# A second layer-norm preparation rewritten: two chained norms computed as one, batches turned as they come

### What is the reference?

```python
def _layernorm(x, axis=-1, eps=1e-05):
    m = jnp.mean(x, axis=axis, keepdims=True)
    v = jnp.var(x, axis=axis, keepdims=True)
    return (x - m) / jnp.sqrt(v + eps)

def _L1_xattn_ref(Q, K, V, Wq, Wk, Wv, Wo, pre_g, pre_b, ln_g, ln_b):
    ...
    Qn = _layernorm(Q, pre_g, pre_b)      # (x - mu) * rsqrt(var + EPS) * g + b
    Kn = _layernorm(K, pre_g, pre_b)
    q = (Qn @ Wq).reshape(B, Lq, H, HD)
    k = (Kn @ Wk).reshape(B, Lk, H, HD)
    v = (V @ Wv).reshape(B, Lk, H, HD)
    scores = jnp.clip(jnp.einsum('bqhd,bkhd->bhqk', q, k) / TEMP, -10000.0, 10000.0)
    ...

x = x + _L0_xattn_ref(_layernorm(x), ctx_1024, mask, ...)   # uses the mask
x = x + _L0_ffn_ref(_layernorm(x), ...)                     # 8 experts, each a full self attention
x = x + _L1_xattn_ref(_layernorm(x), ctx_1024, ctx_1024, ...)
x = x + _L1_ffn_ref(_layernorm(x), ...)                     # three layers of signs
```

### Which lines change?

The second preparation has its own function, `prepare_again`; `prepare_stage` keeps only the first layer's case. The norm of a norm is computed as one norm of x whose root is taken of (1 + EPS) * var + EPS * EPS, once for all 16 tiles. The mask is neither loaded nor turned into `bound` there. VectorE interleaves the four normalisations of x with the context's statistics; TensorE turns batch 0, the context, batch 1, the normalised context, and batches 2 and 3; the two banks of a batch are copied out with gain and bias by ScalarE (bank 0) and VectorE (bank 1). `ctxT2` is copied in one operation from `ctxT`, not in two from PSUM.

```diff
-CONST_WIDTHS = (("ident", P), ("heads16", H0 // KC), ("heads8", H1 // KC), ("first", E), ("eps", 1), ("one", 1))
+CONST_WIDTHS = (("ident", P), ("heads16", H0 // KC), ("heads8", H1 // KC), ("first", E), ("eps", 1), ("eps2", 1), ("one", 1))
...
-def prepare_stage(nc, t, io, name, more, x_in, ahead, affine, rounds):
+def prepare_stage(nc, t, io, name, more, x_in, ahead):
...
-            if rounds == 2:
-                for b in range(B):
-                    normalised(b, t.x, t.x_mv)
...
+def prepare_again(nc, t, io, name, ahead):
+    with ExitStack() as stack:
+        sc = Scope(nc, name, stack)
+        ctx_in, own, c_var, c_std, c_normed, c_turned, c_taken, c_kept = sc.sems(
+            "ctx_in own c_var c_std c_normed c_turned c_taken c_kept")
+        pre_in, std_ready, xn_ready, turned = sc.sems("pre_in std_ready xn_ready turned")
+        xn = sc.sb("xn", [P, T, D])
+        cx = sc.sb("cx", [P, NCTX // P, D])
+        cn = sc.sb("cn", [P, NCTX // P, D])
+        c_stats = sc.sb("c_stats", [P, NCTX // P, 6])
+        c_mv = sc.sb("c_mv", [P, NCTX // P, 2])
+        c_dev = sc.sb("c_dev", [P, 2, NCTX // P])
+        x_bank = lambda b, c: t.ps[:, (b * KC + c + 4) % 8, :]
+        block = stack.enter_context(nc.Block())
+        @block.sync
+        def _(sp):
+            sp.dma_start(cx[:], io["ctx"]).then_inc(ctx_in, 16)
+            sp.dma_start(t.pre[:], io["pre"]).then_inc(pre_in, 16)
+            for out, src, semaphore in ahead:
+                sp.dma_start(out[:], src).then_inc(semaphore, 16)
+        @block.scalar
+        def _(act):
+            nc.scalar.activation(t.std[:], t.x_mv[:, :, 1], ACT.Sqrt, bias=t.eps2, scale=1 + EPS).then_inc(std_ready, 1)
+            act.wait_ge(c_var, 1)
+            nc.scalar.activation(c_dev[:, 0, :], c_mv[:, :, 1], ACT.Sqrt, bias=t.eps).then_inc(c_std, 1)
+            act.wait_ge(pre_in, 16)
+            for b in range(B):
+                act.wait_ge(turned, b + 1)
+                nc.scalar.activation(t.xnT[:, 0, b * S:(b + 1) * S], x_bank(b, 0), ACT.Identity, bias=t.pre[:, 1, 0:1],
+                                     scale=t.pre[:, 0, 0:1])
+                if b == 0:
+                    for c in range(KC):
+                        act.wait_ge(c_turned, c + 1)
+                        src = t.ps[:, c, 0:NCTX]
+                        nc.scalar.copy(t.ctxT[:, c, :], src).then_inc(c_kept, 1)
+                        act.wait_ge(c_kept, c + 1)
+                        kept = t.ctxT[:, c, :].rearrange("p (b k) -> p b k", b=B)
+                        nc.scalar.copy(t.ctxT2[:, c, :, :, :], bcast(kept, 2, 2)).then_inc(c_taken, 1)
+                if b == 1:
+                    for c in range(KC):
+                        act.wait_ge(c_turned, KC + c + 1)
+                        nc.scalar.activation(t.ctxnT[:, c, :], t.ps[:, KC + c, 0:NCTX], ACT.Identity,
+                                             bias=t.pre[:, 1, c:c + 1], scale=t.pre[:, 0, c:c + 1]).then_inc(c_taken, 1)
+        @block.vector
+        def _(dve):
+            steps = Steps(dve, own)
+            def kept(b):
+                dve.wait_ge(turned, b + 1)
+                nc.vector.tensor_scalar(t.xnT[:, 1, b * S:(b + 1) * S], x_bank(b, 1), t.pre[:, 0, 1:2], t.pre[:, 1, 1:2],
+                                        ALU.mult, ALU.add)
+            dve.wait_ge(std_ready, 1)
+            steps.did(nc.vector.reciprocal(t.rstd[:], t.std[:]))
+            steps.wait()
+            for b in range(2):
+                normalise(nc, t, b, xn, t.x, t.x_mv).then_inc(xn_ready, 1)
+            dve.wait_ge(ctx_in, 16)
+            for i in range(NCTX // P):
+                steps.did(nc.vector.bn_stats(c_stats[:, i, :], cx[:, i, :]))
+            steps.wait()
+            for i in range(NCTX // P):
+                last = nc.vector.bn_aggr(c_mv[:, i, :], c_stats[:, i, :])
+            last.then_inc(c_var, 1)
+            normalise(nc, t, 2, xn, t.x, t.x_mv).then_inc(xn_ready, 1)
+            dve.wait_ge(c_std, 1)
+            steps.did(nc.vector.reciprocal(c_dev[:, 1, :], c_dev[:, 0, :]))
+            steps.wait()
+            for i in range(NCTX // P):
+                last = nc.vector.tensor_scalar(cn[:, i, :], cx[:, i, :], c_mv[:, i, 0:1], c_dev[:, 1, i:i + 1],
+                                               ALU.subtract, ALU.mult)
+            last.then_inc(c_normed, 1)
+            normalise(nc, t, 3, xn, t.x, t.x_mv).then_inc(xn_ready, 1)
+            dve.wait_ge(pre_in, 16)
+            for b in range(B):
+                kept(b)
+        @block.tensor
+        def _(pe):
+            def turn_x(b):
+                pe.wait_ge(xn_ready, b + 1)
+                for c in range(KC):
+                    for i in range(TB):
+                        last = nc.tensor.transpose(x_bank(b, c)[:, i * P:(i + 1) * P],
+                                                   xn[:, b * TB + i, c * P:(c + 1) * P], t.ident)
+                last.then_inc(turned, 1)
+            def turn_ctx(n, src):
+                for c in range(KC):
+                    for i in range(NCTX // P):
+                        last = nc.tensor.transpose(t.ps[:, n * KC + c, i * P:(i + 1) * P], src[:, i, c * P:(c + 1) * P],
+                                                   t.ident)
+                    last.then_inc(c_turned, 1)
+            turn_x(0)
+            pe.wait_ge(ctx_in, 16)
+            turn_ctx(0, cx)
+            turn_x(1)
+            pe.wait_ge(c_normed, 1)
+            turn_ctx(1, cn)
+            for b in range(2, B):
+                pe.wait_ge(c_taken, KC * (b - 1))
+                turn_x(b)
...
-            prepare_stage(nc, t, io, "prepare1", [], None, [(W, io["a1"], W_in)] + [
-                (out, io[n], signs_in) for out, n in zip(words + [t.sv], ("k0", "k1", "k2", "sv"))],
-                          (t.pre[:, 0, :], t.pre[:, 1, :]), 2)
+            prepare_again(nc, t, io, "prepare1", [(W, io["a1"], W_in)] + [
+                (out, io[n], signs_in) for out, n in zip(words + [t.sv], ("k0", "k1", "k2", "sv"))])
...
+    const[:, CONST["eps2"]] = EPS * EPS
```

More of the change, by code:

```diff
@@ L136, in _ @@
                 sp.dma_start(out[:], src).then_inc(loaded, 16)
-            for b, semaphore in enumerate(x_in or ()):
+            for b, semaphore in enumerate(x_in):
                 sp.dma_start(t.x[:, b * TB:(b + 1) * TB, :], io["x"][:, b * TB:(b + 1) * TB, :]).then_inc(semaphore, 16)
@@ L169, in _ @@
             for b in range(B):
[L170 to L180, removed]
+                dve.wait_ge(x_in[b], 16)
+                x_moments(nc, t, steps, b, var_ready)
                 if b == 0:
@@ L190, in _ @@
             for b in range(B):
[L191 to L194, removed]
+                normalised(b, t.x, t.x_mv)
         @block.scalar
@@ L200, in root @@
                                      bias=t.eps).then_inc(std_ready, 1)
-            if rounds == 2:
-                for b in range(B):
-                    root(b, t.x_mv)
             act.wait_ge(c_var, 1)
@@ L208, in _ @@
                 act.wait_ge(var_ready, b + 1)
-                if rounds == 2:
-                    act.wait_ge(xn_ready, b + 1)
-                root(b, t.mv if rounds == 2 else t.x_mv)
+                root(b, t.x_mv)
             for c in range(KC):
@@ L226, in _ @@
                     act.wait_ge(turned, b * KC + c + 1)
[L227 to L232, removed]
+                    nc.scalar.copy(t.xnT[:, c, b * S:(b + 1) * S], t.ps[:, (b * KC + c + 4) % 8, :])
         @block.tensor
@@ L245, in _ @@
             for b in range(B):
-                pe.wait_ge(xn_ready, (rounds - 1) * B + b + 1)
+                pe.wait_ge(xn_ready, b + 1)
                 if b == 2:
@@ L1620, in build @@
         t.eps = t.const[:, CONST["eps"]]
+        t.eps2 = t.const[:, CONST["eps2"]]
         t.one = t.const[:, CONST["one"]]
@@ L1638, in build @@
             prepare_stage(nc, t, io, "prepare0", [(t.const, io["const"])], si.sems("x_in0 x_in1 x_in2 x_in3"),
-                          [(rot, io["rot"], W_in), (W, io["a0"], W_in)], None, 1)
+                          [(rot, io["rot"], W_in), (W, io["a0"], W_in)])
             context_attention(nc, t, io, "attn0", H0, W, W_in, order, (D // H0) ** -0.5, True, t.ctxT, None, False)
```

### Where does the old version spend its time?

One profiled execution on the slowest core, in us unless ns is written; L12 is line 12 of the kernel. 1 busy time (PEld: TensorE's weight loads), 2 busy tenths in 40 slices (PEclk: granted clock), 3 DMA queues, 4 the chain that ended last, 5 costly groups with the idle time before them and its releaser, 6 DMA issues. The chain is left out here.

```text
span 2282.7 us, 33574 instructions
## 1 busy us (share of the span) xinstructions
PE 2153.9 (94%) x12708; PEld 1142.7 (50%) x12708; DVE 1620.6 (71%) x2073; ACT 1434.8 (63%) x1766; POOL 682.1 (30%) x606
## 2 busy tenths in 40 slices
PE   6988899999999999999999999999999999397999
PEld 3676444444444444444444444444444433265887
DVE  5657777777777777777777777777777773575432
ACT  2432467777776777777777777777777768245542
POOL 2312033333333343333333333333333332022000
PEclk9989799999999999999999999999999989698999
DMA  2003122222222222222222223222222220100000
GB/s 72 1 19 108 55 92 87 77 79 96 89 90 82 99 77 78 89 92 91 88 98 77 79 77 109 88 84 80 96 79 83 81 73 27 68 1 1 10 10 19
DMA packets 99833, 159.82 MB, mean 70 GB/s; under 512 B 27464, under 2 KB 27848, under 8 KB 99144
## 3 DMA queue, kind: packets, MB, share of 16 engines
q1 hardware_dynamic: 99672, 157.67, 20.2%
HBM read 33.74 MB, written 3.15 MB: 16 GB/s over the span
## 5 line engine op out<-in xcount | busy, mean ns | idle before, releaser
L1221 DVE TENSOR_REDUCE experts_nmx<-ps 128x2 f32<-128x1024 f32 x1024 | 1228.9, 1223 | 373.2 <-PE ps L1061 373.1
L1174 ACT ACTIVATE experts_prob<-ps 128x1024 f32<-128x1024 f32 x1024 | 1020.1, 1024 | 363.1 <-PE ps L1075 359.4
L1091 PE MATMUL ps<-experts_prob,experts_vs 128*32 128x512 f32 x4096 | 543.7, 609 | 2.0 <-ACT experts_out_sb L1210 1.0
L1061 PE MATMUL ps<-experts_ks,experts_qs 48*128 48x512 f32 x2048 | 446.3, 443 | 12.2 <-DVE experts_nmx L1221 9.1
L1075 PE MATMUL ps<-experts_qs,experts_ks 50*128 50x512 f32 x2048 | 445.9, 443 | 11.1 <-DVE experts_nmx L1221 5.5
L1075 PEld LDWEIGHTS ps<-experts_qs,experts_ks 50*128 50x128 f32 x2048 | 193.1, 186 | 293.5 <-issue 169.7
L1061 PEld LDWEIGHTS ps<-experts_ks,experts_qs 48*128 48x128 f32 x2048 | 194.9, 187 | 274.9 <-issue 120.6
L1350 POOL TENSOR_TENSOR experts_parts<-experts_raw,experts_parts 128x512 fp32r<-128x512 f32 x128 | 163.5, 1279 | 525.1 <-PE ps L1075 525.1
L1111 PE MATMUL ps<-main_xnT,expert_weights_wqk 128*128 128x256 f32 x1024 | 266.5, 399 | 4.4 <-ACT experts_raw L1183 2.9
L1111 PEld LDWEIGHTS ps<-main_xnT,expert_weights_wqk 128*128 128x128 f32 x1024 | 183.5, 191 | 77.5 <-issue 42.9
L1374 POOL TENSOR_TENSOR experts_nd<-experts_nd 128x512 f32<-128x512 f32 x64 | 81.8, 1278 | 351.6 <-DMA experts_nd<-kept 341.1
(11 more groups left out here) (174 smaller groups left out, 1633.1 us busy)
## 6 DMA issues: line engine op xcount, KB each, us to landing
experts_qs<-experts_parts SPq DMA_DIRECT2D x384, 128.0 KB, 2.8
experts_ks<-experts_parts SPq DMA_DIRECT2D x384, 128.0 KB, 2.8
experts_nd<-experts_out_sb SPq DMA_DIRECT2D x128, 128.0 KB
experts_nd<-kept SPq DMA_DIRECT2D x128, 128.0 KB
expert_weights_wqk<-in_e_qk SPq DMA_DIRECT2D x8, 514.0 KB, 4.1
experts_qs<-experts_nm SPq DMA_DIRECT2D x256, 8.0 KB
main_x<-in_x SPq DMA_DIRECT2D x4, 512.0 KB, 6.7
expert_weights_wv<-in_e_v SPq DMA_DIRECT2D x8, 256.0 KB, 4.2
```

Source lines behind the costliest of these rows:

```text
L1061: last = nc.tensor.matmul(pair_of("maxima", m, a)[:, j, :], qs[m % 2][rows, slot, q * P:(q + 1) * P], ks[m % 2][rows, slot, :], start=True ...
L1091: last = nc.tensor.matmul(OUT[32 * j:32 * (j + 1), :], vs[m % 2][:, k, G4 * g + j, :, :].rearrange("p d a -> p (d a)"), prob[:, k, j, :], ...
L1174: nc.scalar.activation(prob[:, k, 2 * p:2 * p + 2, :], pair_of("attend", m, a), ACT.Exp, scale=DH ** -0.5)\
L1221: nc.vector.tensor_reduce(nmx[:, q, :, slot], pair_of("maxima", m, a), AX.X, ALU.max, negate=True)\
```

### How fast was the old version?

| | |
|---|---|
| time, median of 3 runs | 2286.74 us (2281.0 to 2287.39) |
| the profiled execution | 2284.45 us, its span 2282.7 us |
| second preparation and its neighbours | 1966 to 1992 us of the span |
| TensorE busy | 2153.9 us, 94% |
| VectorE busy | 1620.6 us, 71% |
| ScalarE busy | 1434.8 us, 63% |
| GpSimd busy | 682.1 us, 30% |

### Did it help?

Change in run time: -0.46%.

| | before | after |
|---|---|---|
| time, median (7 runs each) | 2287.39 us | 2278.09 us (2270.43 to 2280.05) |
| ratio, with its 95% interval | | 0.9954 (0.9936 to 0.9972) |
| timed a second time (15 and 5 runs) | 2288.03 us | 2274.26 us, ratio 0.9935 (0.9922 to 0.9947) |
| span of the profiled execution | 2282.7 us | 2268.5 us |
| the second preparation, table load to the next stage's first product | 25.53 us | 12.26 us |

What follows compares the result with a forecast made beforehand. TensorE was taken to bound the second preparation, ending at about 1980.5 against 1991.92: 11.4 us less, half a microsecond off for waits, called 11. From 2286.7 that gave 2275.7 us, range 2270 to 2281.

Steps and rivals of the forecast that it cites:

- The stage is one chain, so what it loses comes off the end: Second preparation, alone between two meetings of all engines: one chain from table load at 1966.69 to 1991.92; losses shorten the end.
- 11 us less, 2275.7 us in all: Second preparation ends at about 1980.5 against 1991.92, 11.4 us less, called 11 after waits; kernel from 2286.7 to 2275.7 us.
- the time of the 40 turns: TensorE's 40 transposes in the second preparation: 0.28 us each at half clock, 11.2 us; with a clock rise, last near 1979.5.
- the half microsecond that was set aside for waits: Second preparation: half a microsecond taken off the 11.4 us saving for semaphore waits of the context's copies.
- TensorE, no longer VectorE, then bounds the stage: Second preparation: TensorE's last turn near 1979.5, then a last evacuation of about 0.7 us, sets the end at about 1980.5.
- The weights are there in time: Next stage's first products: weights still in the queue at 1976, at little of its rate after, so earlier products find them.
- The clock's phase could put the next stage at the half clock and make the kernel slower: 20 us of products after the stage at half clock, about 19 us more; kernel about 8 us slower, 2295; slower: 0.03.

### Why was the prediction right, and where a term was mis-sized?

The main cause of the gain is the serial VectorE work of the second norm: one round of four normalisations, the statistics of its result and the roots between. In the second preparation (the stage, counted from ScalarE's table load to the first product of the cross attention behind it) it stood ahead of every turn and every copy of x, and the stage stands alone between two meetings of all engines. Taken alone out of the kernel before, it shortened the stage from 25.53 to 15.09 us and the kernel to 0.9958 (0.9942 to 0.9975) of its time. Put back alone into the changed kernel, it lengthened the stage from 12.26 to 24.61 us, all of it ahead of the first turn, and the ratio to before was 0.9991 (0.9979 to 1.0003).

- *The stage is one chain, so what it loses comes off the end*: right. The stage lost 13.27 us. The kernel's time fell by 9.3 us by the medians of the first timing (2287.39 to 2278.09, ratio 0.9954, 0.9936 to 0.9972) and by 13.8 in the second (0.9935, 0.9922 to 0.9947). The 21.0 us behind the stage did not grow.
- *11 us less, 2275.7 us in all*: right in direction and kind, small by 2.3 us as to the stage. The term that was mis-sized is the time of the 40 turns (transposes on TensorE). They were expected at 0.28 us each at the half clock, from four that took 1.12 us, with the rise of the clock past the middle: 9.5 us, from 1970 to 1979.5. They took 7.74 us, from 1969.58 to 1977.32, and TensorE was idle for 0.7 of them. At the half clock (0.50 of 2.4 GHz) eight turns took 1.97 us, 0.25 each. The granted clock was 0.50 until 1973, 0.86 in the microsecond behind it and 1.00 from 1974 on, with 20 of the 40 turns still to start at 1973.9, and at full speed eight turns took 1.09 us. That is 1.7 of the 2.3 us; the half microsecond that was set aside for waits, and not needed on top, is nearly all of the rest. That the first median came within 2.4 us of 2275.7 is in part luck: the stage's 13.3 us would have given 2274.1, and scatter of 4 us the other way covered a saving that was put too low.
- *TensorE, no longer VectorE, then bounds the stage*: wrong. Of the 12.26 us TensorE was busy for 7.03, ScalarE for 7.36 and VectorE for 10.16, nearly without a gap from 1967.85 to 1978.17. The last eight turns had waited 0.50 us until ScalarE had emptied their banks, and VectorE's last copy waited some 0.14 us for them (its four copies took 3.10 us, and 2.96 where none had to wait). Slower turns cost nothing: with the two norms put back the clock rose later, eight turns took 1.92 us in place of 1.58, and it was 8.89 us from the first turn to the stage's end in both kernels. So VectorE and ScalarE hold the stage, nearly tied. With all eight copies of x on ScalarE it took 14.27 us. With the context's work ahead of the batches it took 13.52, 1.26 more, about the 1.30 us that VectorE then waited. The prediction's own figures for VectorE (batch 3 ready at 1976.2, four copies of 0.69 us) come to 1979.0, 12.3 us behind the stage's start; VectorE ended 11.96 behind it. Going by TensorE instead gave 1980.5, 13.8 behind it.
- *The weights are there in time*: right, though not for the reason given, that they were still in the queue at 1976. The weights of the first products were issued at 1967.09 and took 6.6 us, so they had landed by about 1973.7. The later traffic (a DMA share of 0.99 in 1974 to 1976 and 0.38 until 1978) was for the sign layers. The first product followed the last copy by 0.30 us, as before (0.30).
- *The clock's phase could put the next stage at the half clock and make the kernel slower*: it did not happen in the changed kernel; the next stage's first sixteen products took 3.69 us before and after. A small form of it is real. With all copies of x on ScalarE the clock fell to 0.50 in an idle stretch of 1.82 us, not long behind one of 1.16, and these products took 5.15 us, 1.46 more, in the one execution that was profiled.

The Trainium skill, "TensorE: Matmul & The Clock Gate", section "What's actually happening", says that the throttled clock is the default and that activity releases it. The traces agree: the clock stood at 0.50 from 1967 on while TensorE idled before the changed stage's turns, and at 1.00 from 1974 on, with TensorE at work since 1969.58.

The parts of the change do not add up one by one. The new order and the shared copies out of PSUM (with the mask and one copy of the context left out) were worth 0.92 us with two norms in place, and 2.83 us (15.09 to 12.26) with one. Of the 2.83, the order of the work accounts for 1.26 (13.52 with the old order in the changed kernel). The other 1.57 is the shared copies, the mask and the single copy together. Some 0.9 us of it may be the loads: in the kernel before with one norm VectorE waited 1.85 us for context, mask, gain and bias together, and in the changed kernel with the old order 0.94 us for the context only. Sharing alone in the kernel before made the stage 0.38 us longer, as VectorE's copies queued behind its last normalisation. Leaving the mask out and the single copy were not tried alone; the mask's two VectorE operations were 0.28 and 0.29 us, more than half of the 0.92 if they count in full.

### What carries over to other kernels?

Where a stage stands between two meetings of all engines, first look for the engine that is busy while the others wait, and take work off it by algebra: two chained norms without gain between them are one norm with another epsilon, and it paid 10.4 us of a 25.5 us stage here, with the order and the sharing left as they were. Reordering and sharing paid more after that (2.83 us) than before it (0.92), and sharing with the engine that was the bound cost 0.38 us. Then ask again which engine is the bound: it was still VectorE, with ScalarE beside it, and not TensorE as forecast. Read such a change from the stage's own length, which repeated to 0.01 us in two executions, when the whole kernel scatters by several.

### What did the runs show that was not expected?

- The stretch of 1970 us ahead of the stage, with the same code, differed by 4.8 us between profiled executions, and times of one kernel by up to 11.5 us (2280.30 to 2291.76 with the two norms put back; 2270.43 to 2280.05 for the changed kernel). A median of seven gave 9.3 us for a change that the traces put at 13.3.
- ScalarE and VectorE evacuate a 128x512 fp32 bank of PSUM with gain and bias in about the same time: eight in a row took ScalarE 5.83 us (0.73 each), four in a row took VectorE 2.96 (0.74 each). Only the splits of eight to none and four to four were tried.
- The same sixteen fp32 products took 3.69 us at the full clock throughout (1.00), and 5.15 us where the clock was 0.50 until 1984, after a stretch in which TensorE had been idle for 1.16 and again for 1.82 us.
